# The last sums of a two-level mixture of experts: x1 and four blocks accumulated in PSUM by TensorE

**Trace summary.** The page is one execution under the profiler, slowest core; times in us unless marked ns, Lnnn a source line. Parts: engine busy times, 40 slices in busy tenths (PEclk is TensorE's granted clock), DMA queues, the critical chain, the costliest instruction groups (busy, mean ns, idle before and its releaser), DMA issues. The chain is left out here.

```text
span 808.2 us, 19685 instructions
## 1 busy us (share of the span) xinstructions
PE 655.1 (81%) x5550; PEld 549.9 (68%) x5551; DVE 479.6 (59%) x1314; ACT 416.4 (52%) x724; POOL 268.8 (33%) x431
## 2 busy tenths in 40 slices
PE   5677599889519899999999588248889999999941
PEld 4555488778417788888888354227768888888830
DVE  4689845675683777786455378756634444444418
ACT  6789623343415888885544033358745544455500
POOL 4566323356561132332222116622122222222220
PEclk9899899889758999999999767568999999999985
DMA  8777152553534476532120512664132221211436
GB/s 280 218 245 241 41 164 80 144 183 107 162 112 123 107 152 157 156 105 54 46 46 27 189 61 92 204 183 131 30 54 47 53 49 46 52 47 44 144 121 219
DMA packets 97802, 95.30 MB, mean 118 GB/s; under 512 B 59137, under 2 KB 83394, under 8 KB 95490
## 3 DMA queue, kind: packets, MB, share of 16 engines
q1 hardware_dynamic: 87922, 71.25, 31.5%
q0 software_dynamic: 7392, 20.23, 7.1%
q10 hardware_dynamic: 2416, 2.91, 1.2%
HBM read 58.66 MB, written 27.31 MB: 106 GB/s over the span
## 5 line engine op out<-in xcount | busy, mean ns | idle before, releaser
L1106 ACT ACTIVATE U<-Z,tprm 128x256 f32<-128x256 f32 (+1 forms) x352 | 168.2, 529 | 163.9 <-PE Z L1521 106.3
L1519 PE MATMUL Z<-xT,R 128*128 128x256 f16 (+1 forms) x704 | 182.6, 263 | 12.9 <-issue 8.5
L1521 PE MATMUL Z<-xT,R 128*128 128x256 f16 (+1 forms) x704 | 182.7, 262 | 0.0
L1520 PE MATMUL Z<-xT,R 128*128 128x256 f16 (+1 forms) x704 | 181.7, 261 | 0.0
L1301 DVE TENSOR_TENSOR rows<-U 128x512 f16<-128x512 f32 (+1 forms) x176 | 108.9, 619 | 113.7 <-ACT U L1112 110.6
L988 POOL DMA_INDIRECT ys<-yout,yid x76 | 73.9, 973 | 306.4 <-DVE yout L1275 279.9
L1533 PE MATMUL Y<-R,U 128*128 x608 | 167.3, 275 | 2.5 <-DVE yout L1275 2.5
L1534 PE MATMUL Y<-R,U 128*128 x608 | 167.2, 275 | 0.0
L1535 PE MATMUL Y<-R,rows 128*128 x608 | 167.0, 275 | 0.0
L1519 PEld LDWEIGHTS Z<-xT,R 128*128 x704 | 70.8, 101 | 28.6 <-issue 19.0
L1438 PE MATMUL Y<-U,R 128*128 128x256 f16 x256 | 74.1, 289 | 3.8 <-DVE U L1217 3.8
(11 more groups left out here) (258 smaller groups left out, 1089.5 us busy)
## 6 DMA issues: line engine op xcount, KB each, us to landing
stage<-in_L_ffn_W_dram SPq DMA_DIRECT2D x24, 1024.0 KB
stage<-in_adj_dram SPq DMA_DIRECT2D x8, 1024.0 KB, 6.2
U<-in_adj_dram SPq DMA_DIRECT2D x8, 1024.0 KB, 5.4
R<-ys SPq DMA_DIRECT2D x16, 512.0 KB, 6.8
yout<-in_x_dram SPq DMA_DIRECT2D x18, 128.0 KB, 2.2
x_dram<-yout SPq DMA_DIRECT2D x16, 128.0 KB, 2.2
pad_rows<-zeros SPq DMA_DIRECT2D x8, 256.0 KB, 5.3
R<-x_dram SPq DMA_DIRECT2D x1, 2048.0 KB, 9.3
```

Source lines behind the costliest of these rows:

```text
L1106: act.activation(hid[:, c, 0:w], Z[:, c, 0:w], ACT.Relu, bias=tprm[:, h, 2 + c:3 + c], scale=tprm[:, h, 0:1]).then_inc(hid_made, 1)
L1519: pe.matmul(z, hi, xT[:, h, k, wide], start=(k == 0), stop=False)
L1520: pe.matmul(z, hi, xT[:, h, KD + k, wide], start=False, stop=False)
L1521: ins = pe.matmul(z, lo, xT[:, h, k, wide], start=False, stop=(k == KD - 1))
```

**Starting point.**

| | us |
|---|---|
| median of three runs (lowest, highest) | 808.3 (806.59, 808.47) |
| the profiled execution's own time | 810.0 |
| its span in the profile | 808.2 |
| TensorE busy in the span | 655.1 |
| VectorE busy in the span | 479.6 |
| ScalarE busy in the span | 416.4 |
| GpSimd busy in the span | 268.8 |

**Reference program.**

```python
def _moe_level(x, Wr, W1, b1, W2, b2, k):
    probs = softmax(einsum('bsd,de->bse', x, Wr))
    _, top_idx = top_k(probs, k)
    dispatch = one_hot(top_idx, probs.shape[-1]).sum(axis=-2)
    xm = x[:, :, None, :] * dispatch[..., None]
    h = relu(einsum('bsed,edf->bsef', xm, W1) + b1)
    y = einsum('bsef,efd->bsed', h, W2) + b2
    return sum(y * probs[..., None], axis=2)        # an expert not chosen still gives its output for a zero row

def reference(x, adj, ...):
    x1 = x + graph_layer(layernorm(x), adj, W, b)
    h0 = _moe_level(layernorm(x1)[None], Wr0, W1_0, b1_0, W2_0, b2_0, 2)
    return x1 + _moe_level(h0, Wr1, W1_1, b1_1, W2_1, b2_1, 2)[0]
```

**Change tried.** The eight banks of PSUM (two blocks of 256 columns in each) now hold all 16 blocks at once. TensorE writes x1 into each bank first, as an f32 product with the identity over 512 columns, and adds each correction to it. For blocks 3, 7, 8 and 12 TensorE also adds the two result rows, as f32 products with diagonal matrices of the probabilities, which ScalarE makes; ScalarE copies these four blocks from PSUM into `out_all`. VectorE sums the other 12 blocks in two steps, with the addition of x1 as a step of its own gone. SyncE issues the stores, behind the loads in its own program, where ScalarE did.

```diff
         cT_all = stage[:, 0, 0:NG * P]
         x1_all = R[:, EM * WSLOT:NSLOT * WSLOT].bitcast(F32).rearrange("p (j d) -> p j d", j=NB)
         p12 = sb("p12", [P, NB, 2])
+        diag = xr[:, :, :].rearrange("p b (r t) -> p (b r) t", t=P)
         stat = sb("stat", [P, 2, 6])
         mv = sb("mv", [P, 2, 2])
         rstd = sb("rstd", [P, 2])
...
         x1_back = sem("x1_back")
         corr_made = sem("corr_made")
         out_made = sem("out_made")
+        diags_made = sem("diags_made")
+        pe_blocks_made = sem("pe_blocks_made")
+        pe_blocks_kept = sem("pe_blocks_kept")
 
         x_loaded = [sem(f"x_loaded{h}") for h in range(2)]
         x_fetched = [sem(f"x_fetched{h}") for h in range(2)]
...
                     body(g, True, True)
             body(NG, False, True)
 
-        def corr_at(c):
-
-            i = c % (2 * GB)
-            if i < GB:
-                return Zq[:, i, 0:D]
-            if i < GB + 2:
-                return Y[:, i - GB, :]
-            return PM[:, 0:D] if i == GB + 2 else PX[:, 0:KD, :].rearrange("p k t -> p (k t)")
+        def bank_of(k):
+
+            return (PM, PX[:, :, :].rearrange("p k t -> p (k t)"), Zq[:, 0, :], Zq[:, 1, :],
+                    Zq[:, 2, :], Zq[:, 3, :], Y2[:, 0, :], Y2[:, 1, :])[k]
+
+        def bank_blocks(k):
+            c = k // GB * 2 * GB + k % GB
+            return c, c + GB
+
+        def part_at(c):
+            k = c // (2 * GB) * GB + c % GB
+            i = c // GB % 2
+            return bank_of(k)[:, i * D:(i + 1) * D]
+
+        BY_PE = (3, 7, 8, 12)
+
+        def upto(c):
+
+            by_pe = sum(i <= c for i in BY_PE)
+            return c + 1 - by_pe, by_pe
 
         def inside(r):
             return not isinstance(r, int) or 0 <= r < NB
...
                 sp.wait_ge(x1_stored[h], 8 * NB)
             sp.dma_start(x1_all, x1_dram.rearrange("(j p) d -> p j d", p=P)).then_inc(x1_back, 16)
             load_results(1)
+            for c in range(1, NB, 2):
+                made, kept = upto(c)
+                sp.wait_ge(out_made, made)
+                if kept:
+                    sp.wait_ge(pe_blocks_kept, kept)
+                sp.dma_start(out[(c - 1) * P:(c + 1) * P, :].rearrange("(j p) d -> p j d", p=P), out_all[:, c - 1:c + 1, :]).then_inc(out_stored, 16)
             sp.wait_ge(out_stored, 16 * NB // 2)
 
         @block.gpsimd
...
                 act.wait_ge(coef_transposed, l + 1)
                 act.wait_ge(w_lo, 2 * (sum(EXPERTS) if l else EXPERTS[0] + EARLY))
                 act.activation(cT_all, p_cT, ACT.Copy).then_inc(coef_kept, 1)
+                if l == 1:
+                    act.wait_ge(rows_lo, 2 * NB)
+                    for i, c in enumerate(BY_PE):
+                        for r in range(2):
+                            act.activation(diag[:, 2 * i + r, :], ident[:, :], ACT.Copy, scale=p12[:, c, r:r + 1]).then_inc(diags_made, 1)
                 for h in range(2):
                     act.wait_ge(y_sent[h], sent_all(l))
                 load_zero_results(act, l, range(1, GB, 2))
...
             w_high(act, *turn_tiles(EARLY))
             tiles(1)
             results_done(1)
-            for c in range(0, NB, 2):
-                act.wait_ge(out_made, c + 2)
-                act.dma_start(out[c * P:(c + 2) * P, :].rearrange("(j p) d -> p j d", p=P), out_all[:, c:c + 2, :]).then_inc(out_stored, 16)
+            for i, c in enumerate(BY_PE):
+                act.wait_ge(pe_blocks_made, 2 * (i // 2) + 2)
+                act.activation(out_all[:, c, :], part_at(c), ACT.Copy).then_inc(pe_blocks_kept, 1)
 
         @block.vector
         def _(dve):
...
             tiles(1)
 
 
-            dve.wait_ge(x1_back, 16)
-            for g in range(NG):
-                blocks = range(g * GB, (g + 1) * GB)
-                dve.wait_ge(yab_loaded[g], 64)
-                for c in blocks:
-                    dve.wait_ge(corr_made, NB + c + 1)
-                    dve.scalar_tensor_tensor(out_all[:, c, :], yab[:, c, 1, :], p12[:, c, 1:2], corr_at(c), ALU.mult, ALU.add)
-                dve.drain()
-                dve.tensor_tensor(out_all[:, blocks[0]:blocks[0] + GB, :], out_all[:, blocks[0]:blocks[0] + GB, :],
-                                  x1_all[:, blocks[0]:blocks[0] + GB, :], ALU.add)
-                dve.drain()
-                for c in blocks:
-                    dve.scalar_tensor_tensor(out_all[:, c, :], yab[:, c, 0, :], p12[:, c, 0:1], out_all[:, c, :], ALU.mult, ALU.add).then_inc(out_made, 1)
+            for half_of in range(NG // 2):
+                dve.wait_ge(corr_made, NB + (NB - len(BY_PE)) // 2 * (half_of + 1))
+                for g in (2 * half_of, 2 * half_of + 1):
+                    dve.wait_ge(yab_loaded[g], 64)
+                    blocks = [c for c in range(g * GB, g * GB + GB) if c not in BY_PE]
+                    for c in blocks:
+                        dve.scalar_tensor_tensor(out_all[:, c, :], yab[:, c, 1, :], p12[:, c, 1:2], part_at(c), ALU.mult, ALU.add)
+                    dve.drain()
+                    for c in blocks:
+                        dve.scalar_tensor_tensor(out_all[:, c, :], yab[:, c, 0, :], p12[:, c, 0:1], out_all[:, c, :], ALU.mult, ALU.add).then_inc(out_made, 1)
 
         @block.tensor
         def _(pe):
...
             tiles(1)
             transpose_coefficients(1)
 
+            pe.wait_ge(x1_back, 16)
+            for k in range(2 * GB):
+                if k == 5:
+                    pe.wait_ge(coef_kept, 2)
+                if k == 6:
+                    pe.wait_ge(y_scaled, S * sum(TILES))
+                pe.matmul(bank_of(k), ident[:, :], x1_all.rearrange("p (h i b) d -> p h b i d", h=2, b=GB)[:, k // GB, k % GB], start=True, stop=False)
             pe.wait_ge(cb_loaded, 4 * GB * 16)
             pe.wait_ge(coef_kept, 2)
-            for c in range(NB):
-                g, b = c // GB, c % GB
-                if g >= 2:
-                    pe.wait_ge(out_made, (g - 1) * GB)
-                pe.matmul(corr_at(c), cT_all[CW * b:CW * (b + 1), g * P:(g + 1) * P], CB[CW * b:CW * (b + 1), :],
-                          start=True, stop=True).then_inc(corr_made, 1)
+            pe.wait_ge(diags_made, 2 * len(BY_PE))
+
+            def corrections(half_of, by_pe):
+                for k in range(GB * half_of, GB * half_of + GB):
+                    for c in bank_blocks(k):
+                        if (c in BY_PE) != by_pe:
+                            continue
+                        g, b = c // GB, c % GB
+                        if by_pe:
+                            pe.wait_ge(yab_loaded[g], 64)
+                            for r in range(2):
+                                pe.matmul(part_at(c), diag[:, 2 * BY_PE.index(c) + r, :], yab[:, c, r, :], start=False, stop=False)
+                        pe.matmul(part_at(c), cT_all[CW * b:CW * (b + 1), g * P:(g + 1) * P], CB[CW * b:CW * (b + 1), :],
+                                  start=False, stop=(c == bank_blocks(k)[1])).then_inc(pe_blocks_made if by_pe else corr_made, 1)
+
+            for by_pe in (False, True):
+                for half_of in range(2):
+                    corrections(half_of, by_pe)
 
 
 # ---- launch: one core; inputs and outputs as the reference has them ----
```

**Estimate beforehand.** VectorE was taken as the bound at the end: four groups at 2.55 us (10.2 us) end it near 797.3 us, plus 2.6 us for the store and 0.4 us for transfers, giving 800.3 us, between 798.0 and 803.8 us.

**After the run.** New time over old: 0.9967, so close to no change.

The change took the median from 807.4 us to 804.93 us (20 runs each), 2.5 us less where 8 were predicted: a ratio of 0.9967, 95% interval 0.9959 to 0.9974. The measured time lies above the predicted range of 798.0 to 803.8 us.

What follows compares the result with a forecast made beforehand.

Steps and rivals of the forecast that it cites:

- an allowance of 0.4 for the transfers as nearly a second bound: At the end, loads and 2.1 MB of stores together end near 799 us, so 0.4 us was added.
- the same 2.6 us for the store: After VectorE's end near 797.3 us, the last store takes 2.6 us as before, ending the kernel near 799.9 us.
- need about 2 us after it, ScalarE's copies included: TensorE's own blocks wait for the last group's landing and need about 2 us after it, with ScalarE's copies.
- the last group lands near 794 us, 0.5 us before VectorE wants it: At 403 GB/s for 4.2 MB of results, the last group lands near 794 us, 0.5 us ahead of VectorE's need.
- 0.76 us as the most that x1 needs in a bank: From 0.38 us for 256 columns, 512 take at most 0.76 us and eight banks 6.1 us.
- The way to no gain that it named: At half clock eight banks take 12.1 us; corrections hold VectorE until 793.3 us, about 806 us; slower had chance 0.03.
- the clock of the kernel before as full up to 783.14 us: TensorE is free from 776.4 to 783.14 us for x1, clock still full there, half from 784 us.

**Why the prediction was wrong.**

The direction was right and so was the cause of the gain: the addition of x1 on VectorE was on the path. With x1 put into PSUM and all blocks left to VectorE, the end came 27.0 us behind the start of VectorE's scaling of the last tile (the point from which all traces are compared here), where the kernel before needed 32.2. The difference of 5.2 us is four additions of 1.30 us, as the kernel before has them. That kernel measured 0.9947 of the kernel before (0.9931 to 0.9964).

The main cause of the miss is what the four blocks on TensorE did to the stores: they held back half of the output. The whole change ended 28.8 us behind that point, 1.8 us later than x1 alone, although VectorE was done 1.6 us sooner. The prediction had 23.9 us for it, before an allowance of 0.4 for the transfers as nearly a second bound. They were not one: their engines were busy for a share of 0.17 between 796 and 800 us, while the stores were held. The 4.9 us between are three terms.

- **Step: "the same 2.6 us for the store".** This failed by 2.3 us. The prediction took the end as VectorE's end and one store behind it. In fact the store of blocks 8 and 9 waits for ScalarE's copy of block 8, that copy waits for block 12, and the six blocks behind 9 queue after it on SyncE. Half of the output left at once from 798.50 us in the trace of the whole change, and the span ended 4.9 us later. With the stores put in another order, so that two and not four stood behind the copy, the end came at 27.4 us, though that copy came no sooner.
- **Step: "need about 2 us after it, ScalarE's copies included".** From the landing at 794.77 us to the first of these stores it took 3.7 us, 1.7 more than this, so the stores began 1.1 us after VectorE's end. TensorE summed block 12 in 3.2 us, at a granted clock of 0.50. The prediction saw the half clock in the kernel before and did not carry it to these products. With TensorE kept busy by products of zeros while it waited, the clock stayed at 1.00, the block took 1.6 us, and the end came at 27.5 us. The Trainium skill, in "TensorE: Matmul & The Clock Gate", section "Part 1: The HAM clock gate", says that the throttled clock is the default and activity lifts it. The traces bear this out in part: the clock was 1.00 with the added products, but without them it stayed at 0.50 from 788 to 796 us though TensorE was busy for 3.77 and 3.82 of each 4 us.
- **Step: "the last group lands near 794 us, 0.5 us before VectorE wants it".** Counted from the last scaling this was 18.0 us; it landed at 20.2, VectorE waited 1.16 us for it and ended 1.5 us later than forecast, the third term. It was not contention: with every store held until the loads had landed, the landing was still 20.2 us behind. The bulk of the bytes was through at 18.1 us, as bytes over rate say, and the landing was seen 2.0 us later: in the run with the stores held the rate fell from 334 to 21 GB/s, a small rest moved for about 1.6 us more, and the landing came 0.4 us behind it. The prediction had nothing for this tail; why the rest is late no run shows.

A smaller error cost nothing. The prediction put 0.76 us as the most that x1 needs in a bank; a bank took 0.86 us at the full clock, two rows of 0.43 us, because an f32 product shows as two rows and the row read was one of them. The corrections still waited 0.76 us for their operand, so x1 held nothing up. The way to no gain that it named (x1 at half clock holding VectorE until 793.3 us) did not happen: the clock was 1.00 from 776 to 784 us and VectorE started when the first quarter had landed. That was luck in part. The prediction took the clock of the kernel before as full up to 783.14 us, but from 780 to 784 us it was 0.61 in the mean, with TensorE busy for 0.86 of the 4 us:

```profile
780.00:784.00 4.00, 0.86 (x8) 0.78 (x12) 0.00 (x0) 0.00 (x0) 0.00 (x0) 0.61 0.37 103
```

In the whole change TensorE was busy there for 3.90 of the 4 us, with x1's products and the corrections, and the clock stayed at 1.00.

The steps do not add in the clocked medians as they do in the traces: the point of the last scaling moves by up to 3.5 us from profile to profile, and the interval of the whole change (0.9959 to 0.9974) overlaps those of x1 alone, of the other order of stores and of the busy TensorE. That these three are better rests on the traces' ends, one profile each, of 27.0, 27.4 and 27.5 us against 28.8 and 28.9 us in the two of the whole change; how far the order of stores, the clock and the four blocks would go together was not tried.

**What to carry to other kernels.**

When work is moved off the bound engine, follow each moved piece to its store: in an in-order queue one late piece holds every finished piece behind it, and the tail is then the bytes that leave at once, not one store. Give a helper engine the pieces whose inputs come first and whose stores are issued last, or leave them where they are. Here early inputs were tried with early stores, and late stores with late inputs, but not early inputs with late stores; the removal of one pass (5.2 us) was worth more without the sharing of the rest. Take durations for the new products at the clock that the engine will have in that stretch, and count a last landing from the end of the stream with its own delay.

**What the runs showed of the hardware.**

- In the whole change TensorE's granted clock fell to 0.50 with no idle gap in the sums longer than 1.6 us: it was 1.00 until 784 us, 0.91 from 784 to 788 us with TensorE busy for 1.75 of 4 us, and then 0.50, and it stayed there with 3.8 of 4 us busy (788 to 796 us). With blocks 2, 3, 6 and 7 on TensorE it stayed at 0.50 from 792 to 800 us with TensorE busy all the time. Six products of 512 columns in each wait kept it at 1.00.
- With every store held, the last of eight queued loads landed 2.0 us after the rate had dropped from 334 to 21 GB/s. With stores beside it, it landed as late (20.2 us behind the last tile's scaling in both), but their bytes hide the drop.
- Stores of 256 KB that left together ended later with their number: 2.5 us after the issue of a single last one, and after the first issue 3.3 us for two, 4.9 us for four and 7.2 us for seven.
- An f32 product takes two rows in the trace, each of two cycles for a column: 512 columns cost 0.86 us at the full clock, 4 x 512 / 2.4 GHz being 0.853. The Trainium skill, in "FP8 and Floating Point Precision", section "TensorE Precision Notes", gives four passes for f32, and the trace agrees.
